# Context attention's queries: projected in their own stage, in place of a weight matrix folded ahead

## The chip, the cores and the metric

The kernel runs on the 8 cores of one Trainium2 chip, without any exchange between them. The input holds two batch elements. Four cores share one, and each of the four ends with its own 32 of the 128 rows. The time is device microseconds of the slowest core, from launch to end; the kernel before takes 277.35 us (median of 3 runs, 277.3 to 277.43).

## The reference

A perceiver of two layers: each layer adds to `x` (2 x 128 x 512) an attention over a long context `ctx_768` (2 x 2048 x 384), then a second mixing layer, then a feed-forward part. The change is in the first step of layer 1, the single-head attention over the context:

```
def _L1_xattn_ref(query, key, value, Wq, bq, Wk, bk, Wv, bv):
    q = jnp.einsum('bqd,dh->bqh', query, Wq) + bq      # query = layernorm(x), 128 x 512
    k = jnp.einsum('bkd,dh->bkh', key, Wk) + bk        # key = ctx_768, 2048 x 384
    v = jnp.einsum('bkd,dh->bkh', value, Wv) + bv
    scores = jnp.einsum('bqh,bkh->bqk', q, k)
    weights = jax.nn.softmax(scores, axis=-1)
    return jnp.einsum('bqk,bkh->bqh', weights, v)
```

No key is ever formed. With q = XN Wq + bq, the scores are (q Wk^T) ctx^T + q bk, so that a 128 x 384 matrix takes the place of the queries and the context itself that of the keys. The step just before it is layer 0's feed-forward part, a router: each row gets a gate sigmoid(XN Wg), the 64 rows of the highest gates are picked, and a small attention with 16 heads runs on them:

```
gate = jax.nn.sigmoid((token_inputs @ Wg)[..., 0])
_, idx = jax.lax.top_k(gate, C)
attn_in = jnp.take_along_axis(token_inputs, idx[..., None], axis=1)
```

## The kernel before, in words

The program is written by hand, engine by engine: each engine executes its list in the order in which it stands, and semaphores alone order the engines against one another. There is no loop over rows: 128 rows fill the partitions, and the stages follow each other (layer 0's context attention, its gated scan, the router, layer 1's context attention, its local attention, its experts). Names and lines that matter here:

- `mm` (L1171) is one TensorE product, `turn` (L1196) a transpose by the identity. A product of float32 runs as two passes, so the trace shows two matmul records for it (x8 are four products); a transpose is one. `stay_warm(n, bank)` issues n products of the identity by itself, 128 columns each, whose result nobody reads.
- `norm` is the layer norm on VectorE: `bn` (L820), `mv`, `var_eps`, `rstd` on POOL, then `XN` (L827). `turn_norm` turns XN into XT.
- The router: after the scan's output product (`gwo`, `gyt`) and its norm, VectorE sums XN by the gate weights (`gate_junk`, L1013), ScalarE takes an exponential (`ez`, L722), VectorE makes the gate `gsel` (L1017). TensorE turns it into a row for all partitions (`grow_ps`), VectorE counts ranks (`f_junk`) and makes the selection matrix `f_sel` (L1025), TensorE picks rows by it (`f_sel`, `XN`), ScalarE copies them (`f_xt`), and the queries and keys of the 64 rows follow (`fw_q`, `fw_k`).
- The folded matrix: Wq Wk^T (512 x 384) and Wq bk as a 385th column. `turn_wk` has turned Wk in the scan stage (`cw_kt`). `turn_wq` turns Wq by 16 transposes (`cw_qt`, copied by ScalarE), `fold_weights(c, heads)` makes 16 products of 128 x 385 in four banks, `take_folded` copies them (`cw_qk`, `cw_qkb`), `fold_bias` makes the row bq Wk^T (`c_bias`). These products stand at seven places between the router's own.
- Behind the router's last product (`fw_o`, `f_ot`) come the norm, `turn_norm(3, 0)` and the copy to `XT`; then 12 products of XT by `cw_qk` give the 128 x 384 matrix, ScalarE and VectorE split it into `c_qk_hi` and `c_qk_lo`, and the scores against the context follow.

TensorE's list sets the order around the change: a product that stands ahead of the router's own runs first, whatever waits behind it.

Of the kernel before, what the change touches and what calls it, by code (L numbers as in the profile page):

```python
# [19 lines left out]
ACT = mybir.ActivationFunctionType  # L20
# [4 lines left out]
P = 128  # L25
PARTS = CORES // BATCH
OWN = P // PARTS
D = 512
KD = D // P
PAIRS_OF_TILES = (slice(0, KD // 2), slice(KD // 2, KD))  # L30
KEYS = 2048
CD = 384
KC = CD // P
# [18 lines left out]
WK_BANKS = (7, 5, 1, 3)  # L52
WQT_BANKS = (6, 3, 7, 4)
GATE_BANKS = (3, 3, 7, 6)
WEIGHED_BANKS = (4, 5)
VAR_BANKS = (0, 2)
FOLD_BANKS = (5, 6, 1, 4)
MH, MDH = 16, 32
# [11 lines left out]
def perceiver_program(nc, a, out):  # L70
    ctx = ExitStack()
    with ctx:
# [8 lines left out]
        def at(name, offset, shape, dt=F32):  # L81
            return nc.alloc_sbuf_tensor_at(name, shape, dt, offset=offset)
# [3 lines left out]
        def keep(name, shape, dt=F32):  # L86
            size = 4
            for n in shape[1:]:
                size *= n
            t = at(name, cursor[0], shape, dt)  # L90
            cursor[0] += (size + 31) // 32 * 32
            assert cursor[0] <= KREG, (name, cursor[0] - KREG)
            return t
# [51 lines left out]
        c_qb = keep("c_qb", [P, 1])  # L145
        cw_qkb = keep("cw_qkb", [P, KD])
        c_max4 = keep("c_max4", [P, NCH])
# [89 lines left out]
        cw_q = at("cw_q", KREG, [P, KD, D])  # L237
        cw_kt = at("cw_kt", VREG + 24576, [P, KD, CD + 1])
        cw_qt = at("cw_qt", KREG + 8192, [P, KD, D])
        cw_qk = at("cw_qk", PREG + 43008, [P, KD, CD])  # L240
        c_bias = at("c_bias", ot_x_at, [P, CD + 1])
        cw_k = at("cw_k", PREG + 43008, [P, KC, D])
# [69 lines left out]
        def sem(name):  # L312
            return ctx.enter_context(nc.semaphore(name))
# [48 lines left out]
        CQK_PS, CQB_PS = 1, 2  # L362
        wqt_ps, wqt_done, folded_ps, folded_done, cbias_ps, cbias_done = (
            sem(n) for n in ("wqt_ps", "wqt_done", "folded_ps", "folded_done", "cbias_ps", "cbias_done"))
        cqk_hi_done, cqk_lo_done, cqb_done = (
# [27 lines left out]
        def _(sp):  # L393
# [56 lines left out]

            sp.wait_ge(folded_ps, KD)
            wide(aw_k[:, :, :], a["L1_attn_w_qkv"][:, D:2 * D], aw_in)
            wide(aw_v[:, :, :], a["L1_attn_w_qkv"][:, 2 * D:3 * D], aw_in)
            row(bias_out[:, :], a["L1_attn_b_out"], abias_in)

            sp.wait_ge(cbias_ps, 1)
            row(a_bv[:, :], a["L1_attn_b_qkv"][2 * D:3 * D], abias_in)
# [88 lines left out]
        def _(act):  # L546
# [8 lines left out]
            def copy(out_ap, in_ap, scale=1.0):  # L555
                return act.activation(out_ap, in_ap, ACT.Copy, scale=scale)  # L556

            def take_xt(count, bank):

                act.wait_ge(xt_ps, count)  # L560
                copy(XT[:, :, :], by_tile(bank, KD)).then_inc(xt_ready, 1)
# [79 lines left out]
            def take_wk(h, bank):  # L641
                act.wait_ge(wk_ps, h + 1)
                copy(cw_kt[:, h, 0:CD], PS[:, bank, 0:CD]).then_inc(wk_done, 1)
                if h == KD - 1:

                    act.wait_ge(cbias_in, 32)
                    copy(cw_kt[:, :, CD:CD + 1], c_bk[:, :].unsqueeze(2)).then_inc(wk_done, 1)

            def take_wq(h, bank):
                act.wait_ge(wqt_ps, h + 1)  # L650
                copy(cw_qt[:, h, :], PS[:, bank, :]).then_inc(wqt_done, 1)

            def take_folded(c, bank):
                act.wait_ge(folded_ps, c + 1)
                copy(cw_qk[:, c, :], PS[:, bank, 0:CD])
                copy(cw_qkb[:, c:c + 1], PS[:, bank, CD:CD + 1]).then_inc(folded_done, 1)

            take_xt(2, 2)
# [53 lines left out]
            def take_cx_hi(i):  # L712

                copy(cx_hi[:, 4 * i:4 * i + 4, :], cx[:, 4 * i:4 * i + 4, :]).then_inc(cxhi_done, 1)
# [3 lines left out]
            take_cx_hi(1)  # L718
            for h in range(KD):
                take_wq(h, WQT_BANKS[h])  # L720
            act.wait_ge(z_done, 1)
            act.activation(ez[:, :], z[:, :], ACT.Exp, scale=-1.0).then_inc(ez_done, 1)  # L722
            take_cx_hi(2)
            take_folded(0, FOLD_BANKS[0])
            take_folded(1, FOLD_BANKS[1])
            act.wait_ge(f_ps, FXT_PS)
            copy(f_xt[:, :, :, :], PS[:, 2, :].rearrange("p (k i t) -> p k i t", i=2, t=CAP)).then_inc(f_act, 1)
            act.wait_ge(f_ps, FSELT_PS)
            copy(f_selt[:, :], PS[0:CAP, 3, 0:P]).then_inc(f_act, 1)
            take_cx_hi(3)  # L730
            act.wait_ge(f_ps, FQK_PS)
# [4 lines left out]
            copy(f_v[:, :], PS[:, 6, :]).then_inc(f_act, 1)  # L736
            take_folded(2, FOLD_BANKS[2])
            act.wait_ge(f_ps, FOT_PS)
            copy(f_ot[:, :, :], by_tile(2, KD)).then_inc(f_act, 1)
            take_folded(3, FOLD_BANKS[3])  # L740


            act.wait_ge(cbias_ps, 1)
            copy(c_bias[:, :], PS[:, 5, 0:CD + 1]).then_inc(cbias_done, 1)
            take_xt(3, 0)
            act.wait_ge(c_ps, CQK_PS)
            copy(c_qk_hi[:, :, :], by_tile(2, KC)).then_inc(cqk_hi_done, 1)
# [421 lines left out]
        def _(pe):  # L1169
            def mm(bank_ap, lhsT, rhs, first, last):  # L1170
                return pe.matmul(bank_ap, lhsT, rhs, start=first, stop=last)  # L1171
# [14 lines left out]
            def tile(b, width=P):  # L1186
                return slice(b * width, (b + 1) * width)

            def stay_warm(count, bank):

                for _ in range(count):
                    mm(PS[:, bank, 0:P], ident[:, :], ident[:, :], True, True)

            def turn(out_ap, in_ap):
                n = in_ap.shape[0]
                return pe.transpose(out_ap, in_ap, ident[0:n, 0:n])  # L1196
# [253 lines left out]

            def turn_wq(h):
                for c in range(KD):
                    ins = turn(PS[:, WQT_BANKS[h], tile(c)], cw_q[:, c, tile(h)])
                ins.then_inc(wqt_ps, 1)

            def fold_weights(c, heads):

                for h in heads:
                    ins = mm(PS[:, FOLD_BANKS[c], 0:CD + 1], cw_qt[:, h, tile(c)], cw_kt[:, h, :], h == 0, h == KD - 1)
                if h == KD - 1:  # L1460
                    ins.then_inc(folded_ps, 1)

            def fold_bias():

                for h in range(KD):
                    ins = mm(PS[tile(h, OWN), 5, 0:CD + 1], c_bq[:, h:h + 1].to_broadcast([P, OWN]), cw_kt[:, h, :], True, True)
                ins.then_inc(cbias_ps, 1)

            rows_into(1)
# [5 lines left out]

            pe.wait_ge(cwq_in, 16)
            for h in range(KD):
                turn_wq(h)


            pe.wait_ge(wk_done, KD + 1)
            pe.wait_ge(wqt_done, KD)
            fold_weights(0, (0, 1, 2, 3))
            fold_weights(1, (0, 1))
            pe.wait_ge(gsel_done, 1)
            turn(PS[:, 0, 0:P], gsel[:, 0:1].to_broadcast([P, P])).then_inc(grow_ps, 1)
            fold_weights(1, (2, 3))
            fold_weights(2, (0,))
            pe.wait_ge(sel_done, 2)
# [5 lines left out]
            pe.wait_ge(fw_in, 48)  # L1495
            fold_weights(2, (1, 2))
            pe.wait_ge(f_act, FXT_DONE)
# [13 lines left out]

            pe.wait_ge(folded_done, 2)
            chosen_values((0,))
# [12 lines left out]
            chosen_values((2, 3)).then_inc(f_ps, 1)  # L1526
            fold_weights(2, (3,))
            pe.wait_ge(f_act, FEXP_DONE)
            for m in range(KD):
                ins = turn(PS[:, 0, tile(m)], f_p[:, 2 * m:2 * m + 2, :].rearrange("p i t -> p (i t)"))  # L1530
            ins.then_inc(f_ps, 1)
            fold_weights(3, (0,))
            stay_warm(1, 3)

            pe.wait_ge(folded_done, 3)
            pe.wait_ge(f_dve, FPT_DONE)
# [14 lines left out]
            pe.wait_ge(fwo_in, 16)  # L1551
            fold_weights(3, (1,))
            pe.wait_ge(f_act, FOT_DONE)
            add_product(3, lambda k: f_ot[:, k, :], lambda k: fw_o[:, k, :], KD).then_inc(f_ps, 1)


            fold_weights(3, (2, 3))
            fold_bias()
            stay_warm(1, 7)
            turn_norm(3, 0)  # L1560

            quarters = fold[:, 0:1].to_broadcast([P, P])

            pe.wait_ge(cbias_done, 1)
            pe.wait_ge(folded_done, KD)
            for d in range(KC):
                mm(PS[:, 2, tile(d)], c_bias[:, tile(d)], quarters, d == 0, False)
            mm(PS[:, 1, 0:1], quarters, c_bias[:, CD:CD + 1], True, False)
            pe.wait_ge(xt_ready, 3)
            for d in range(KC):  # L1570
                for k in range(KD):
                    ins = mm(PS[:, 2, tile(d)], cw_qk[:, k, tile(d)], XT[:, k, :], False, d == KC - 1 and k == KD - 1)
            ins.then_inc(c_ps, 1)
            for k in range(KD):
                ins = mm(PS[:, 1, 0:1], XT[:, k, :], cw_qkb[:, k:k + 1], False, k == KD - 1)
            ins.then_inc(c_ps, 1)
# [190 lines left out]
```

## Time and profile before

| | |
|---|---|
| median of 3 runs | 277.35 us (277.3 to 277.43) |
| the profiled execution's own time | 276.87 us |
| span of its slowest core (core 0) | 274.8 us |
| spans of the eight cores | 270.3 to 274.8 us |
| TensorE busy | 262.5 us (96%) |
| weight loads / VectorE / ScalarE / POOL busy | 201.4 / 126.8 / 113.6 / 26.1 us |
| TensorE's share of the chain that ended last | 87% |

The span runs from the first to the last instruction of the core; the time holds about 2 us around it. Times in the rows below are microseconds from the start of the span. "Busy" on TensorE means that a product is under way, also one that nobody waits for, so that the share of 96% tells little; what a piece of a stage costs is read from what the next instruction of another engine waited for.

### The profile page before, as it was taken

What the parts mean: (1) busy time and instruction counts of PE and PEld (TensorE: products, weight loads), DVE (VectorE), ACT (ScalarE), POOL (GpSimd) and SP (SyncE); (2) the same over time, 40 slices, a digit from 0 to 9 for tenths busy, and PEclk for the clock granted to TensorE, in tenths of its full rate; (3) what the DMA queues carried; (4) which work ended last, traced back from release to release, by engine and by line L of the source; (5) the groups of instructions that cost most, each with busy time, mean ns of one, the idle gap of its engine ahead of it and who ended that gap; (6) DMA issues with size and microseconds to landing.
All of it is one profiled execution on the core that took longest, in us unless ns stands there. A gap on an engine that the chain in (4) does not pass through costs nothing.

```text
span 274.8 us, 4234 instructions; the slowest of 8 cores (270.3 to 274.8 us)
## 1 busy us (share of the span) xinstructions
PE 262.5 (96%) x1717; PEld 201.4 (73%) x1717; DVE 126.8 (46%) x249; ACT 113.6 (41%) x248; POOL 26.1 (9%) x37
## 2 busy tenths in 40 slices
PE   7999999999999997979989989899999999999996
PEld 7778888888887886868668565556659796794662
DVE  0378253464275786565231953414331461426422
ACT  1386346364445667575225418631220430025010
POOL 1000500000000000000012000079101000200000
PEclk9999889999999999999999988999999999999999
DMA  5987100000002100981999800520008999999000
GB/s 146 286 259 195 45 0 4 1 0 2 0 0 84 69 2 6 283 292 49 285 331 301 281 15 1 193 76 0 0 3 145 316 325 293 265 253 354 5 2 12
DMA packets 24018, 35.57 MB, mean 129 GB/s; under 512 B 4192, under 2 KB 10416, under 8 KB 24000
## 3 DMA queue, kind: packets, MB, share of 16 engines
q1 hardware_dynamic: 23568, 34.52, 41.9%
q10 hardware_dynamic: 432, 0.79, 1.0%
q8 instruction: 14, 0.23, 0.3%
q14 instruction: 4, 0.03, 0.0%
HBM read 35.24 MB, written 0.07 MB: 128 GB/s over the span
## 4 chain that ended last, share of the span: by engine, by line
PE 87%; DVE 7%; ACT 3%; issue 2%; POOL 0%; DVEq 0%; POOLq 0%; ACTq 0%
PE PS L1171 76%; PE PS L1196 8%; DVE negmax L864 3%; PE PS L1708 3%; ACT probs L598 1%; ACT cw_qt L556 1%; DVE probs_t L874 1%; ACT ct_hi L556 0%; DVE ot_x L890 0%; ACT c_p L750 0%; DVE bn L820 0%; DVE c_max L1067 0%; DVE c_pt_lo L832 0%; DVE gprob_t L985 0%; DVE ct_lo L832 0%
## 5 line engine op out<-in xcount | busy, mean ns | idle before, releaser
L832 DVE TENSOR_TENSOR kst<-PS,kst 64x512 fp32r<-64x512 f32 x32 | 22.0, 689 | 24.8 <-ACT kst L556 24.2
L556 ACT ACTIVATE kst<-PS 64x512 fp32r<-64x512 f32 x32 | 19.0, 592 | 13.9 <-PE PS L1171 13.5
L488 POOL TENSOR_TENSOR rstd<-var_eps,nhalf 128x1 f32<-128x1 f32 (+1 forms) x6 | 3.3, 552 | 218.4 <-DVE var_eps L822 218.4
L598 ACT ACTIVATE probs<-PS,negmax 128x512 f32<-128x512 f32 x32 | 21.5, 685 | 4.5 <-DVE negmax L867 4.5
L1171 PEld LDWEIGHTS PS<-ident 128*128 128x128 f32 x122 | 17.5, 218 | 6.0 <-issue 4.1
L1171 PE MATMUL PS<-ident 128*128 128x128 f32 x122 | 19.4, 309 | 1.6 <-POOL ident L491 1.6
L864 DVE TENSOR_REDUCE negmax<-PS 128x1 f32<-128x1024 f32 x16 | 19.4, 1220 | 2.1 <-PE PS L1171 2.0
L1171 PE MATMUL PS<-ct_hi,wkv_hi 128*128 128x512 f32 x48 | 18.5, 406 | 0.9 <-ACT wkv_hi L556 0.6
L1171 PE MATMUL PS<-wkv_hi,ct_hi 128*128 128x512 f32 x48 | 19.1, 398 | 0.0
L1171 PE MATMUL PS<-probs_t,vx 128*64 128x128 f32 x256 | 15.7, 275 | 3.2 <-DVE ot_x L890 3.2
L1171 PE MATMUL PS<-wkv_lo,ct_hi 128*128 128x512 f32 x48 | 18.8, 392 | 0.0
L1171 PE MATMUL PS<-wkv_hi,ct_lo 128*128 128x512 f32 x48 | 18.7, 391 | 0.0
L1171 PE MATMUL PS<-ct_lo,wkv_hi 128*128 128x512 f32 x48 | 18.5, 405 | 0.0
L1171 PE MATMUL PS<-ct_hi,wkv_lo 128*128 128x512 f32 x48 | 18.3, 401 | 0.0
L1196 PE MATMUL PS<-ident,probs 128*128 128x128 f32 x128 | 17.7, 273 | 0.0
L1171 PEld LDWEIGHTS PS<-probs_t,vx 128*64 128x64 f32 x256 | 13.9, 137 | 5.0 <-issue 5.0
L1196 PEld LDWEIGHTS PS<-ident,probs 128*128 128x128 f32 x128 | 15.3, 140 | 3.1 <-ACT probs L598 0.2
L874 DVE COPY probs_t<-PS 128x512 f32<-128x512 f32 x16 | 10.9, 687 | 12.6 <-PE PS L1196 12.6
L556 ACT ACTIVATE vx<-PS 128x512 f32<-128x512 f32 x14 | 8.4, 601 | 15.8 <-PE PS L1171 15.8
L1171 PE MATMUL PS<-kst,q_hi 128*128 128x512 f32 x32 | 14.3, 448 | 0.4 <-ACT probs L598 0.4
L531 POOL TENSOR_TENSOR cx_lo<-cx,cx_hi 128x1536 fp32r<-128x1536 f32 x4 | 13.6, 3432 | 6.9 <-DVE f_gate L1029 6.9
L556 ACT ACTIVATE probs_t<-PS 128x512 f32<-128x512 f32 x16 | 9.5, 601 | 11.4 <-PE PS L1196 11.4
(306 smaller groups left out, 487.9 us busy)
## 6 DMA issues: line engine op xcount, KB each, us to landing
e_val<-in_L_ffn_values SPq DMA_DIRECT2D x4, 1024.0 KB, 13.1
cx<-in_ctx SPq DMA_DIRECT2D x1, 3072.0 KB, 17.9
ctx_in<-in_ctx SPq DMA_DIRECT2D x3, 768.0 KB, 7.8
wq_x<-in_L_xattn_Wq SPq DMA_DIRECT2D x1, 1024.0 KB, 13.4
wo_x<-in_L_xattn_Wo SPq DMA_DIRECT2D x1, 1024.0 KB, 6.9
gwv<-in_L_attn_Wv SPq DMA_DIRECT2D x1, 1024.0 KB, 8.0
gwg<-in_L_attn_Wg SPq DMA_DIRECT2D x1, 1024.0 KB, 14.7
gwo<-in_L_attn_Wo SPq DMA_DIRECT2D x1, 1024.0 KB, 15.6
```

Source lines behind the costliest of these rows:

```text
L488: pool.tensor_tensor(rstd[0:rows, :], var_eps[0:rows, :], nhalf[0:rows, :], ALU.pow).then_inc(norm_rstd, 1)
L531: pool.tensor_tensor(cx_lo[:, here, :], cx[:, here, :], cx_hi[:, here, :].bitcast(F32), ALU.subtract).then_inc(cxlo_done, 1)
L556: return act.activation(out_ap, in_ap, ACT.Copy, scale=scale)
L598: act.activation(probs[:, j, :], PS[:, j, :], ACT.Exp, bias=negmax[:, n:n + 1], accum_out=sums[:, n, j:j + 1]).then_inc(exp_done, 1)
L832: return dve.tensor_tensor(out_ap, full, high.bitcast(F32), ALU.subtract)
L864: ins = dve.tensor_reduce(negmax2[:, n, i:i + 1], PS[:, 2 * i:2 * i + 2, :], AX.XY, ALU.max, negate=True)
L874: dve.tensor_copy(probs_t[n % 3][:, j, :], PS[:, TURN_BANKS[(NCH * n + j) % len(TURN_BANKS)], :]).then_inc(pt_dve, 1)
L1171: return pe.matmul(bank_ap, lhsT, rhs, start=first, stop=last)
L1196: return pe.transpose(out_ap, in_ap, ident[0:n, 0:n])
L1708: ins = pe.matmul(PS[tile(g, OWN), bank, 0:width], lhsT(g, k), rhs(g, k), start=k == 0, stop=k == slices - 1)
```

## The change

The folded matrix goes, with all that makes and copies it: `turn_wq`, `fold_weights`, `fold_bias` on TensorE, `take_wq`, `take_folded` and the copy of `c_bias` on ScalarE. In the context attention, the queries are projected from XT (16 products of 128 columns, four to a group), ScalarE copies each group with its bias (`c_q`), and 12 products of `c_q` by the turned key weights `cw_kt` give the 128 x 384 matrix. Three calls of `stay_warm` stand where fold work stood. SyncE issues `aw_k`, `aw_v` and `bias_out` without the wait for the folded matrix, and the wait ahead of `a_bv` is for the new matrix. ScalarE's pieces of `cx_hi` move up.

```diff
             sp.wait_ge(x_done, 3)
             row(bias_v[:, :], a["L1_xattn_bv"], bias_v_in)
             wide(aw_q[:, :, :], a["L1_attn_w_qkv"][:, 0:D], aw_in)
-            sp.wait_ge(folded_ps, KD)
             wide(aw_k[:, :, :], a["L1_attn_w_qkv"][:, D:2 * D], aw_in)
             wide(aw_v[:, :, :], a["L1_attn_w_qkv"][:, 2 * D:3 * D], aw_in)
             row(bias_out[:, :], a["L1_attn_b_out"], abias_in)
-            sp.wait_ge(cbias_ps, 1)
+            sp.wait_ge(c_ps, CQK_PS)
             row(a_bv[:, :], a["L1_attn_b_qkv"][2 * D:3 * D], abias_in)
...
             take_cx_hi(0)
             take_cx_hi(1)
-            for h in range(KD):
-                take_wq(h, WQT_BANKS[h])
+            act.wait_ge(gx_ps, 1)
+            take_cx_hi(2)
             act.wait_ge(z_done, 1)
             act.activation(ez[:, :], z[:, :], ACT.Exp, scale=-1.0).then_inc(ez_done, 1)
-            take_cx_hi(2)
-            take_folded(0, FOLD_BANKS[0])
-            take_folded(1, FOLD_BANKS[1])
+            take_cx_hi(3)
             act.wait_ge(f_ps, FXT_PS)
...
             copy(f_selt[:, :], PS[0:CAP, 3, 0:P]).then_inc(f_act, 1)
-            take_cx_hi(3)
...
             copy(f_v[:, :], PS[:, 6, :]).then_inc(f_act, 1)
-            take_folded(2, FOLD_BANKS[2])
             act.wait_ge(f_ps, FOT_PS)
             copy(f_ot[:, :, :], by_tile(2, KD)).then_inc(f_act, 1)
-            take_folded(3, FOLD_BANKS[3])
-            act.wait_ge(cbias_ps, 1)
-            copy(c_bias[:, :], PS[:, 5, 0:CD + 1]).then_inc(cbias_done, 1)
             take_xt(3, 0)
+            act.wait_ge(cbias_in, 32)
+            for m in range(KD):
+                act.wait_ge(cq_ps, m + 1)
+                act.activation(c_q[:, m, :], PS[:, CQ_BANKS[m], 0:P], ACT.Identity, bias=c_bq[:, m:m + 1]
+                               ).then_inc(cq_done, 1)
             act.wait_ge(c_ps, CQK_PS)
             copy(c_qk_hi[:, :, :], by_tile(2, KC)).then_inc(cqk_hi_done, 1)
...
-            pe.wait_ge(cwq_in, 16)
-            for h in range(KD):
-                turn_wq(h)
-            pe.wait_ge(wk_done, KD + 1)
-            pe.wait_ge(wqt_done, KD)
-            fold_weights(0, (0, 1, 2, 3))
-            fold_weights(1, (0, 1))
+            stay_warm(4, 0)
             pe.wait_ge(gsel_done, 1)
             turn(PS[:, 0, 0:P], gsel[:, 0:1].to_broadcast([P, P])).then_inc(grow_ps, 1)
-            fold_weights(1, (2, 3))
-            fold_weights(2, (0,))
             pe.wait_ge(sel_done, 2)
...
             pe.wait_ge(fw_in, 48)
-            fold_weights(2, (1, 2))
             pe.wait_ge(f_act, FXT_DONE)
...
             chosen_values((2, 3)).then_inc(f_ps, 1)
-            fold_weights(2, (3,))
+            stay_warm(2, 3)
             pe.wait_ge(f_act, FEXP_DONE)
...
-            fold_weights(3, (0,))
             stay_warm(1, 3)
-            pe.wait_ge(folded_done, 3)
             pe.wait_ge(f_dve, FPT_DONE)
...
             pe.wait_ge(fwo_in, 16)
-            fold_weights(3, (1,))
             pe.wait_ge(f_act, FOT_DONE)
             add_product(3, lambda k: f_ot[:, k, :], lambda k: fw_o[:, k, :], KD).then_inc(f_ps, 1)
-            fold_weights(3, (2, 3))
-            fold_bias()
-            stay_warm(1, 7)
+            stay_warm(8, 7)
             turn_norm(3, 0)
...
+            pe.wait_ge(cwq_in, 16)
+            pe.wait_ge(wk_done, KD)
             pe.wait_ge(xt_ready, 3)
-            for d in range(KC):
-                for k in range(KD):
-                    ins = mm(PS[:, 2, tile(d)], cw_qk[:, k, tile(d)], XT[:, k, :], False, d == KC - 1 and k == KD - 1)
-            ins.then_inc(c_ps, 1)
-            for k in range(KD):
-                ins = mm(PS[:, 1, 0:1], XT[:, k, :], cw_qkb[:, k:k + 1], False, k == KD - 1)
+            def row_queries(m):
+                full_mm(PS[:, CQ_BANKS[m], 0:P], lambda k: cw_q[:, k, tile(m)], lambda k: XT[:, k, :], KD
+                        ).then_inc(cq_ps, 1)
+            def add_keys(h):
+                pe.wait_ge(cq_done, h + 1)
+                for d in range(KC):
+                    ins = mm(PS[:, 2, tile(d)], cw_kt[:, h, tile(d)], c_q[:, h, :], h == 0 and d == 0, h == KD - 1 and d == KC - 1)
+                return ins
+            row_queries(0)
+            row_queries(1)
+            add_keys(0)
+            row_queries(2)
+            add_keys(1)
+            row_queries(3)
+            add_keys(2)
+            add_keys(3).then_inc(c_ps, 1)
+            for h in range(KD):
+                ins = mm(PS[:, 1, 0:1], c_q[:, h, :], c_bk[:, h:h + 1], h == 0, h == KD - 1)
             ins.then_inc(c_ps, 1)
```

TensorE's list at the router's head, before (out, then its two operands; in brackets what it waits for; `cw_kt,cw_qt` are fold products):

```order
L1171 MATMUL PS<-gwo,gyt 128x512
L1196 MATMUL PS<-ident,cw_q 128x128 [waits cwq_in]
L1196 MATMUL PS<-ident,cw_q 128x128 x15
L1171 MATMUL PS<-cw_kt,cw_qt 128x385 [waits wqt_done,wk_done]
L1171 MATMUL PS<-cw_kt,cw_qt 128x385 x5
L1196 MATMUL PS<-ident,gsel 128x128 [waits gsel_done]
L1171 MATMUL PS<-cw_kt,cw_qt 128x385 x3
L1171 MATMUL PS<-f_sel,XN 128x128 [waits sel_done]
L1171 MATMUL PS<-f_sel,XN 128x128 x3
L1196 MATMUL PS<-ident,f_gate 64x128 [waits f_dve]
L1171 MATMUL PS<-cw_kt,cw_qt 128x385 [waits fw_in]
```

The same place in the changed kernel:

```order
L1147 MATMUL PS<-gwo,gyt 128x512
L1147 MATMUL PS<-ident 128x128 x4
L1172 MATMUL PS<-ident,gsel 128x128 [waits gsel_done]
L1147 MATMUL PS<-f_sel,XN 128x128 [waits sel_done]
L1147 MATMUL PS<-f_sel,XN 128x128 x3
L1172 MATMUL PS<-ident,f_gate 64x128 [waits f_dve]
L1147 MATMUL PS<-fw_q,f_xt 64x512 [waits f_act,fw_in]
```

Sixteen transposes and eleven fold products have left the four gaps between the scan's output and the router's queries; four idle products stand in the first of them.

TensorE's list of the changed kernel in the context attention, from the turned norm on (`XT,cw_q` are the projected queries, `c_q,cw_kt` the products by the key weights):

```order
L1172 MATMUL PS<-ident,XN 128x128 [waits xn_ready]
L1172 MATMUL PS<-ident,XN 128x128 x3
L1147 MATMUL PS<-XT,cw_q 128x128 [waits xt_ready,wk_done,cwq_in]
L1147 MATMUL PS<-XT,cw_q 128x128 x7
L1147 MATMUL PS<-c_q,cw_kt 128x128 [waits cq_done]
L1147 MATMUL PS<-c_q,cw_kt 128x128 x2
L1147 MATMUL PS<-XT,cw_q 128x128 x4
L1147 MATMUL PS<-c_bk,c_q 128x1 x4
```

The first rows of two groups and what follows them are shown; the groups alternate up to the last, and where 12 products of XT by `cw_qk` stood, 28 stand now, in a row with four waits for ScalarE's copies.

## Rows read from the trace of the kernel before

**Rows 1.** The cores: span and mean granted clock.

```profile
core 0: 274.8 us, clock 0.979
```

**Rows 2.** The chain that ended last, in the router: start, us, what.

```profile
174.09 4.12 PE PS L1171 x12
```

**Rows 3.** Timeline from the scan's output to the gate: start, us, engine, line, operation.

```profile
171.44 0.70 DVE L820 BATCH_NORM_STATS2 bn<-PS 128x6 f32<-128x512 f32 x1 [2.61 <-PE PS L1171]
...
174.09 4.12 PE L1171 MATMUL PS<-cw_kt,cw_qt 128*128 128x385 f32 x12 [0.94 <-ACT cw_qt L556]
...
175.09 0.16 DVE L1017 RECIPROCAL gsel<-ez 128x1 f32<-128x1 f32 x1
...
178.05 0.27 PE L1196 MATMUL PS<-ident,gsel 128*128 128x128 f32 x1
```

**Rows 4.** Timeline from the turned gate to the router's queries.

```profile
178.16 2.11 PE L1171 MATMUL PS<-cw_kt,cw_qt 128*128 128x385 f32 x6
...
179.12 0.54 DVE L1025 TENSOR_SCALAR f_sel<-iota_key,rank_gt,rank_eq 128x64 f32<-128x64 f32 x2
...
180.10 1.05 PE L1171 MATMUL PS<-f_sel,XN 128*128 128x128 f32 x8
...
181.10 1.46 PE L1171 MATMUL PS<-cw_kt,cw_qt 128*128 128x385 f32 x4
181.19 0.60 ACT L556 ACTIVATE f_xt<-PS 128x512 f32<-128x512 f32 x1 [0.98 <-PE PS L1171]
...
182.49 0.64 PE L1171 MATMUL PS<-fw_q,f_xt 128*64 128x512 f32 x1
```

**Rows 5.** Timeline of the router's softmax.

```profile
192.24 0.63 ACT L734 ACTIVATE f_p<-f_p 128x512 f32<-128x512 f32 x1 [5.45 <-DVE f_p L1040]
...
193.01 0.60 PE L1196 MATMUL PS<-ident,f_p 128*128 128x128 f32 x4
...
193.64 0.69 DVE L1043 COPY f_pt<-PS 128x512 f32<-128x512 f32 x1 [1.44 <-PE PS L1196]
...
194.44 1.11 PE L1171 MATMUL PS<-f_v,f_pt 64*128 64x64 f32 x16
```

**Rows 6.** Timeline: one copy of 128 x 128 with a bias; then the query matrix.

```profile
166.00 0.37 ACT L679 ACTIVATE gsig<-PS,g_nbg 128x128 f32<-128x128 f32 x1
...
205.28 0.60 ACT L556 ACTIVATE XT<-PS 128x512 f32<-128x512 f32 x1 [0.53 <-PE PS L1196]
...
205.93 2.94 PE L1171 MATMUL PS<-XT,cw_qk 128*128 128x128 f32 x24
...
208.71 0.95 PE L1171 MATMUL PS<-cw_qkb,XT 128*128 128x1 f32 x8
208.91 0.49 ACT L556 ACTIVATE c_qk_hi<-PS 128x384 fp32r<-128x384 f32 x1 [3.04 <-PE PS L1171]
```

**Rows 7.** Timeline of TensorE: the start on core 0, later idle products, cores 3 and 5.

```profile
1.59 5.79 PE L1171 MATMUL PS<-ident 128*128 128x128 f32 x28 [1.59 <-POOL ident L491]
7.22 0.60 PE L1196 MATMUL PS<-ident,ctx_in 128*128 128x128 f32 x4
...
234.99 1.95 PE L1171 MATMUL PS<-ident 128*128 128x128 f32 x16
236.77 1.08 PE L1171 MATMUL PS<-pick,XN 128*128 128x32 f32 x8
...
1.59 4.95 PE L1171 MATMUL PS<-ident 128*128 128x128 f32 x28 [1.59 <-POOL ident L491]
6.37 0.60 PE L1196 MATMUL PS<-ident,ctx_in 128*128 128x128 f32 x4
...
1.59 6.24 PE L1171 MATMUL PS<-ident 128*128 128x128 f32 x28 [1.59 <-POOL ident L491]
7.66 0.60 PE L1196 MATMUL PS<-ident,ctx_in 128*128 128x128 f32 x4
```

**Rows 8.** One stretch of core 0: busy us (x instructions) by engine, granted clock, DMA.

```profile
2.00:4.00 2.00, 2.00 (x11) 2.00 (x11) 0.00 (x0) 1.28 (x1) 0.00 (x0) 1.00 0.64 140
```

More of the change, by code:

```diff
@@ L52 @@
 WK_BANKS = (7, 5, 1, 3)
-WQT_BANKS = (6, 3, 7, 4)
 GATE_BANKS = (3, 3, 7, 6)
@@ L56 @@
 VAR_BANKS = (0, 2)
-FOLD_BANKS = (5, 6, 1, 4)
+CQ_BANKS = (4, 5, 6, 7)
 MH, MDH = 16, 32
@@ L145, in perceiver_program @@
         c_qb = keep("c_qb", [P, 1])
-        cw_qkb = keep("cw_qkb", [P, KD])
         c_max4 = keep("c_max4", [P, NCH])
@@ L237, in perceiver_program @@
         cw_q = at("cw_q", KREG, [P, KD, D])
[L238 to L241, printed above, removed]
+        cw_kt = at("cw_kt", VREG + 24576, [P, KD, CD])
+        c_q = at("c_q", ot_x_at, [P, KD, P])
         cw_k = at("cw_k", PREG + 43008, [P, KC, D])
@@ L362, in perceiver_program @@
         CQK_PS, CQB_PS = 1, 2
-        wqt_ps, wqt_done, folded_ps, folded_done, cbias_ps, cbias_done = (
-            sem(n) for n in ("wqt_ps", "wqt_done", "folded_ps", "folded_done", "cbias_ps", "cbias_done"))
+        cq_ps, cq_done = sem("cq_ps"), sem("cq_done")
         cqk_hi_done, cqk_lo_done, cqb_done = (
@@ L643, in take_wk @@
                 copy(cw_kt[:, h, 0:CD], PS[:, bank, 0:CD]).then_inc(wk_done, 1)
[L644 to L656, printed above, removed]
             take_xt(2, 2)
@@ L1449, in _ @@
             variance(1)
[L1451 to L1463, printed above, removed]
-                for h in range(KD):
-                    ins = mm(PS[tile(h, OWN), 5, 0:CD + 1], c_bq[:, h:h + 1].to_broadcast([P, OWN]), cw_kt[:, h, :], True, True)
-                ins.then_inc(cbias_ps, 1)
             rows_into(1)
@@ L1474, in _ @@
             ins.then_inc(gx_ps, 1)
-            pe.wait_ge(cwq_in, 16)
-            for h in range(KD):
-                turn_wq(h)
-            pe.wait_ge(wk_done, KD + 1)
-            pe.wait_ge(wqt_done, KD)
-            fold_weights(0, (0, 1, 2, 3))
-            fold_weights(1, (0, 1))
+            stay_warm(4, 0)
             pe.wait_ge(gsel_done, 1)
             turn(PS[:, 0, 0:P], gsel[:, 0:1].to_broadcast([P, P])).then_inc(grow_ps, 1)
-            fold_weights(1, (2, 3))
-            fold_weights(2, (0,))
             pe.wait_ge(sel_done, 2)
@@ L1509, in chosen_values @@
                 return ins
-            pe.wait_ge(folded_done, 2)
             chosen_values((0,))
@@ L1551, in _ @@
             pe.wait_ge(fwo_in, 16)
-            fold_weights(3, (1,))
             pe.wait_ge(f_act, FOT_DONE)
             add_product(3, lambda k: f_ot[:, k, :], lambda k: fw_o[:, k, :], KD).then_inc(f_ps, 1)
-            fold_weights(3, (2, 3))
-            fold_bias()
-            stay_warm(1, 7)
+            stay_warm(8, 7)
             turn_norm(3, 0)
-            quarters = fold[:, 0:1].to_broadcast([P, P])
-            pe.wait_ge(cbias_done, 1)
-            pe.wait_ge(folded_done, KD)
-            for d in range(KC):
-                mm(PS[:, 2, tile(d)], c_bias[:, tile(d)], quarters, d == 0, False)
-            mm(PS[:, 1, 0:1], quarters, c_bias[:, CD:CD + 1], True, False)
-            pe.wait_ge(xt_ready, 3)
-            for d in range(KC):
-                for k in range(KD):
-                    ins = mm(PS[:, 2, tile(d)], cw_qk[:, k, tile(d)], XT[:, k, :], False, d == KC - 1 and k == KD - 1)
-            ins.then_inc(c_ps, 1)
-            for k in range(KD):
-                ins = mm(PS[:, 1, 0:1], XT[:, k, :], cw_qkb[:, k:k + 1], False, k == KD - 1)
+            pe.wait_ge(cwq_in, 16)
+            pe.wait_ge(wk_done, KD)
+            pe.wait_ge(xt_ready, 3)
+            def row_queries(m):
[16 more added lines that the diff above has]
+                ins = mm(PS[:, 1, 0:1], c_q[:, h, :], c_bk[:, h:h + 1], h == 0, h == KD - 1)
             ins.then_inc(c_ps, 1)
```

## The prediction, made blind

> **What bounds the kernel now.** I read the cores first, then the chain of waits, then the timeline of the two stages that the change touches. The end is set by core 0 [rows 1], so the working is core 0's. The chain runs through TensorE across the router, the fold products among it [rows 2]; but the chain only steps back along the engine that was busy, and the fold products wait for nothing in the router. So I ask at each place whether the router's own next product stood behind one of them. It did, at three places. The gate was ready at 175.09 + 0.16 = 175.25, while its turn on TensorE began at 178.05, behind six fold products [rows 3]. The selection was ready at 179.12 + 0.54 = 179.66; its products began at 180.10, behind three more [rows 4]. The picked rows were copied by 181.19 + 0.60 = 181.79; the router's queries began at 182.49, behind another two [rows 4]. At the end of the router the new XT is ready at 205.88 and the query matrix follows at once, at 205.93 [rows 6]: there TensorE itself is the path, and so it stays until the scores.
>
> **What it gives back.** A released product starts 0.05 us after its input, by the step from XT to its product [rows 6]. With the fold gone:
> - The gate's turn begins at 175.30 in place of 178.05: 2.75 us.
> - The selection's products begin 0.05 behind the selection, not 0.44: 0.39 us.
> - The router's queries begin at 0.05 behind the copy, not 0.70: 0.65 us.
> - In the softmax the exponential ends at 192.87 and its turns began at 193.01 (0.09 to gain); the turned softmax ends at 194.33 and the values began at 194.44 (0.06) [rows 5]. Together 0.15 us; the `stay_warm` left there is shorter than what it replaces.
>
> Sum 3.94 us. The fold products ahead of `fw_o` and behind it lie beside a copy and a norm, and I count nothing for them. The 16 transposes of Wq lie beside the norm that begins at 171.44 [rows 3], so they count nothing either. The copies of the folded matrix lie beside ScalarE's waits. At the moved pieces of `cx_hi`, ScalarE waits for the scan's output first and has the third piece behind it well before the gate's exponential, and the fourth before the picked rows; POOL's subtraction from them starts with the gate's product, some 3 us earlier, and is needed only behind the scores. SyncE's `aw_k`, `aw_v` and `bias_out` now follow `aw_q` directly. `aw_q` itself waits for the router's last product; these weights are used after the whole context attention, so the order of the four costs nothing. `a_bv` waits for the new matrix, which comes at nearly the old time, and the next transfers wait for the scores anyway.
>
> **What it costs.** The matrix took 12 products, now 28: sixteen more, 32 passes. The 24 passes of before take 208.71 - 205.93 = 2.78 us from first start to the next group's start, 0.116 each [rows 6], so 32 cost 3.71 us, all on the path. By the 16 passes of the idle products, 236.77 - 234.99 = 1.78 us or 0.111 each [rows 7], it would be 3.55. The new wait: each group of keys waits for ScalarE's copy of its queries, and behind it on TensorE stand all later groups, the scores, and thus VectorE's maxima. A copy with a bias of this size takes 0.37 us [rows 6], and the result is ready for ScalarE 208.91 - 208.71 = 0.20 us after the next start on TensorE [rows 6], so with 0.05 for the release 0.62 us. The cover is a group of queries, 8 passes or 0.93 us, and for the last copy a group of keys, 6 passes or 0.70 us. All four are hidden, the last by 0.08. The four products for the bias column stay as they were. From below the wait costs 0, from above 4 x 0.62 = 2.5 us if no cover held; I take 0, as even the shortest cover is longer than the copy.
>
> So at an unchanged clock the change gives 3.94 and costs 3.71: -0.23 us. The profiled execution took 276.87 us and the median is 0.48 above it; on the median that is 277.12. What the router gains, the context attention pays: the fold was work for gaps, and it had outgrown them.
>
> **What the clock does with the gaps.** The gaps are now open. The scan's products end at 171.4; four idle products add 8 passes of 0.111, to 172.3. Then TensorE stands still to 175.3 (3.0 us), turns one tile, stands still for 1.6 us (178.05 to 179.66 before), does the selection and a turn, and stands still again until the copy. From 172.3 to 178.7 it works about 1.1 of 6.4 us. The trace of before has no such stretch: the longest gap in the router is 0.94 us, and the products behind it are not slow (12 passes in 4.12 us) [rows 3]. The one place where TensorE has stood still longer is the start. There, after 1.59 us without work, 28 passes of the idle product take 5.63 us up to the next instruction, 0.20 each, where the same pass takes 0.111 later [rows 7]: the lower of its two levels (1.2 of 2.4 GHz), although the clock column reads 1.00 there [rows 8], so that durations and not that column must be read. Up to its return to the higher level, the lower one cost core 0 5.63 - 28 x 0.111 = 2.5 us; core 3, the first of the eight, 4.78 - 3.11 = 1.7; core 5, the last, 3.0 [rows 7]. From below a fall costs 0, if the gaps are too short for it, as 0.94 was. From above it costs 3.0 and, if it comes ahead of the selection's eight passes, 0.9 more. The new stretch is nearer to the start than to a gap of 0.94, so I take the fall, at 2.3 us, the middle of the cores' 1.7 and 3.0; the router's eight query products and the value products behind them follow each other without a wait and should bring the clock back, as the idle products did at the start.
>
> The Trainium skill (TensorE: Matmul & The Clock Gate, section Why this matters for your kernels) tells to leave no long idle gaps between bursts of products, as the clock goes back to half behind one; by this rule the result is 279.4, by the row of 0.94 us alone 277.1, and no run so far shows a fall within the kernel.
>
> **Forecast:** 277.35 - 0.23 + 2.3 = 279.4 us, slower. Chance 0.50; its own range is 278.3 to 280.7.
>
> **Rivals.**
> - The clock holds. For it: the longest of the new gaps, 3.0 us, is broken by a turn, the second by the selection, and nothing in the trace shows a fall after a start. Against: the stretch is five sixths empty. It decides at the eight passes of the selection: if they take about 1.05 us as before [rows 4] and the first pair of the router's queries 0.64, there is no fall. Then 277.1, with bounds of 0.6 either way (passes of 0.111 give 276.96; 0.1 us more at each of three releases and the last copy uncovered by some tenths give 277.7). Chance 0.38: of it 0.15 faster, 0.20 the same, 0.03 slower.
> - The router gains nothing, since something other than the fold holds it, and the 3.71 us stay: 277.35 + 3.71 = 281.1. For it: the chain shows TensorE alone there [rows 2]. Against: the three inputs stood ready 0.4 to 2.8 us [rows 3, 4]. Chance 0.05.
> - The clock holds, but TensorE waits for ScalarE's copies of the queries at every group: up to 277.1 + 2.5 = 279.6. For it: the last copy is covered by 0.08 us only. Against: the other three have 0.3 us to spare. Chance 0.07.
>
> **How the numbers follow.** About 0.2% (0.55 us) is what a measurement of this kernel can tell from no change. Slower is 0.50 + 0.03 + 0.05 + 0.07 = 0.65, the same 0.20, faster 0.15. The range runs from 276.7, near the lower end of the case where the clock holds, to 280.7, the forecast's 2.3 replaced by 3.0 and a half of the selection's 0.9 and a little of the copies; outside lie the rival at 281.1, the worst fall and a few hundredths of a faster result.
>
> **What would show it.** After the change, the gate's turn should begin within 0.1 us of the gate, some 4 us after the scan's output; the selection's eight passes should take 1.7 to 2 us in place of 1.05 and the first pass of `fw_q` well over its 0.64, and passes later in the router the old time. From XT's end to the copy of `c_qk_hi` it should be 3.03 + 3.71 = 6.7 us, with no wait of TensorE for `c_q`. The forecast is wrong if those passes keep their old time, or if the gate's turn still waits; the sum at an unchanged clock is wrong if the stretch from the scan's norm to `c_qk_hi`, less what slow passes take, moves by more than 0.6 us.

## The result, and the profile after

The changed kernel takes 279.46 us (median of 17 runs, 277.95 to 281.41), the kernel before 277.19 in the same comparison (17 runs, 274.42 to 277.95): a ratio of 1.0086, 95% interval 1.0047 to 1.0125, some 2.4 us slower. The forecast was 279.4. The profiled execution took 278.03 us.

The cores, span and mean granted clock, against [rows 1]:

```profile
core 0: 275.9 us, clock 0.977
...
core 5: 272.5 us, clock 0.991
```

Core 0 is longer by only 1.1 us, but the kernel before reached the scan's norm 1.59 us later on it (171.44 [rows 3] against 169.85 below): there core 0 had run at 0.81 of the clock from 27 to 42 us too (both kernels did so on this core for some 15 us ahead of the router). So the stage is compared by itself. From the norm behind the scan (`bn`) to the copy of the query matrix (`c_qk_hi`) it takes 210.13 - 169.85 = 40.28 us, before 208.91 - 171.44 = 37.47 [rows 3, 6]: **2.81 us more**. Behind it the time is the same: from that copy to the end of the span 65.77 us, before 65.89.

The timeline of core 0 in the router (start, duration, engine, line, operation, in brackets the idle time before), against [rows 3, 4]:

```profile
169.65 1.05 PE L1147 MATMUL PS<-ident 128*128 128x128 f32 x8
169.85 0.70 DVE L796 BATCH_NORM_STATS2 bn<-PS 128x6 f32<-128x512 f32 x1 [2.53 <-PE PS L1147]
...
173.50 0.16 DVE L993 RECIPROCAL gsel<-ez 128x1 f32<-128x1 f32 x1
173.72 0.32 PE L1172 MATMUL PS<-ident,gsel 128*128 128x128 f32 x1 [3.02 <-DVE gsel L993]
...
174.84 0.54 DVE L1001 TENSOR_SCALAR f_sel<-iota_key,rank_gt,rank_eq 128x64 f32<-128x64 f32 x2
...
175.43 2.08 PE L1147 MATMUL PS<-f_sel,XN 128*128 128x128 f32 x8 [1.39 <-DVE f_sel L1001]
...
177.54 0.60 ACT L550 ACTIVATE f_xt<-PS 128x512 f32<-128x512 f32 x1 [2.88 <-PE PS L1147]
178.03 0.26 ACT L550 ACTIVATE f_selt<-PS 64x128 f32<-64x128 f32 x1
178.28 1.09 PE L1147 MATMUL PS<-fw_q,f_xt 128*64 128x512 f32 x1 [0.56 <-ACT f_selt L550]
...
180.87 1.06 PE L1147 MATMUL PS<-fw_q,f_xt 128*64 128x512 f32 x1
...
182.20 0.59 PE L1147 MATMUL PS<-fw_q,f_xt 128*64 128x512 f32 x1
...
183.71 0.60 ACT L550 ACTIVATE f_qk<-PS 128x512 f32<-128x512 f32 x1 [5.42 <-PE PS L1147]
```

Read the brackets on TensorE first: 3.02, 1.39 and 0.56 us idle, each ended by the router's own input, with no fold work between. The gate's turn begins 0.06 us behind the gate and 3.87 behind `bn`, before 6.61 [rows 3]: 2.74 us come back. The selection begins 0.05 behind `f_sel`, before 0.44 [rows 4]. Then read the durations: the selection's eight passes take 2.08 in place of 1.05, the first queries 1.09 and 1.06 in place of 0.64 and 0.59, and at 182.20 they are at 0.59. Those passes ran at half speed.

The windows of the same stretch: length, busy us (x instructions) of PE, PEld, DVE, ACT and POOL, granted clock, DMA:

```profile
172.00:173.00 1.00, 0.00 (x0) 0.00 (x0) 0.89 (x3) 0.00 (x0) 0.00 (x0) 1.00 0.37 55
173.00:174.00 1.00, 0.28 (x1) 0.13 (x1) 0.36 (x4) 0.92 (x2) 0.00 (x0) 1.00 0.61 172
174.00:175.00 1.00, 0.04 (x1) 0.00 (x0) 0.80 (x5) 0.65 (x1) 0.00 (x0) 1.00 0.96 344
175.00:176.00 1.00, 0.57 (x2) 0.57 (x3) 0.62 (x3) 0.00 (x0) 0.26 (x1) 0.50 1.02 395
...
181.00:182.00 1.00, 1.00 (x6) 0.34 (x4) 0.00 (x0) 0.00 (x0) 1.00 (x1) 0.59 0.00 0
182.00:183.00 1.00, 1.00 (x6) 0.32 (x4) 0.00 (x0) 0.00 (x0) 1.00 (x2) 1.00 0.00 0
```

The granted clock (third column from the right) goes to 0.50, the lower level, behind the empty stretch, stays there for some 6.8 us, and comes back while TensorE works. It does so on all eight cores, on core 5 for the shortest time (3.4 us). The Trainium skill (TensorE: Matmul & The Clock Gate, section Why this matters for your kernels) warns of long idle gaps between bursts for this reason; this trace agrees, with 0.50 where the kernel before had 1.00 at the same steps.

The query matrix, against [rows 6]:

```profile
202.81 0.60 ACT L550 ACTIVATE XT<-PS 128x512 f32<-128x512 f32 x1 [6.99 <-PE PS L1172]
203.55 2.02 PE L1147 MATMUL PS<-XT,cw_q 128*128 128x128 f32 x16 [0.78 <-ACT XT L550]
...
208.53 1.56 PE L1147 MATMUL PS<-c_q,cw_kt 128*128 128x128 f32 x12
208.74 0.37 ACT L720 ACTIVATE c_q<-PS,c_bq 128x128 f32<-128x128 f32 x1 [1.20 <-PE PS L1147]
...
209.93 0.95 PE L1147 MATMUL PS<-c_bk,c_q 128*128 128x1 f32 x8
210.13 0.49 ACT L550 ACTIVATE c_qk_hi<-PS 128x384 fp32r<-128x384 f32 x1 [1.02 <-PE PS L1147]
```

From its first product to the start of the bias column it takes 209.93 - 203.55 = 6.38 us, before 2.78 [rows 6]: 3.60 more. The last group of key products has no bracket, and no other has one: TensorE did not wait for any copy of `c_q`.

The chain of waits, against [rows 2], where it stood on TensorE alone (start, us, what):

```profile
173.50 0.17 DVE gsel L993
173.68 0.04 issue
173.72 0.34 PE PS L1172
...
174.84 0.55 DVE f_sel L1001 x2
175.38 0.04 issue
175.43 2.09 PE PS L1147 x8
```

It now passes through the router's own steps on VectorE, ScalarE and POOL. On the chips of the experiments most executions, of the kernel before too, had some cores at 0.81 of the clock for a long stretch, so the spans below are of the single cores whose mean granted clock was at least 0.98.

### The profile page after: what moved, and what is told of

It is laid out like the page before. It is cut to its first block, busy times and chain, and to the rows that moved or that the text cites. A ratio compares the mean times of both kernels' runs of the same rounds, so it can differ in the third digit from the quotient of the medians.

```text
span 275.9 us, 4214 instructions; the slowest of 8 cores (272.5 to 275.9 us)
## 1 busy us (share of the span) xinstructions
PE 256.8 (93%) x1711; PEld 199.5 (72%) x1711; DVE 126.8 (46%) x249; ACT 110.4 (40%) x238; POOL 26.1 (9%) x37
## 4 chain that ended last, share of the span: by engine, by line
PE 74%; issue 12%; DVE 9%; ACT 3%; POOL 1%; DVEq 0%; POOLq 0%; ACTq 0%
PE PS L1147 64%; PE PS L1172 7%; DVE negmax L840 3%; PE PS L1658 3%; ACT probs L592 1%; DVE probs_t L850 1%; POOL gprob_t L517 1%; POOL rstd L482 1%; DVE XN L803 1%; DVE bn L796 1%; ACT ct_hi L550 0%; DVE ot_x L866 0%; ACT c_p L726 0%; DVE gate_junk L989 0%; DVE c_pt_lo L808 0%
## 5 line engine op out<-in xcount | busy, mean ns | idle before, releaser
L1147 PEld LDWEIGHTS PS<-ident 128*128 128x128 f32 x148 | 21.2, 218 | 6.6 <-issue 4.9
L1147 PE MATMUL PS<-ident 128*128 128x128 f32 x148 | 23.1, 307 | 1.6 <-POOL ident L485 1.6
L1147 PE MATMUL PS<-ct_lo,wkv_hi 128*128 128x512 f32 x48 | 17.9, 394 | 0.0
L1147 PE MATMUL PS<-ct_hi,wkv_lo 128*128 128x512 f32 x48 | 17.7, 390 | 0.0
```

## The experiments

Two questions were open. First, is it the clock that turns a balance near zero into a loss, and if so, does the one long gap ahead of the gate's turn bring the fall (theory A) or does any of the sparse places suffice (theory B)? Second, do gain and cost have the sizes of the sum? All spans, with the kernel before on the same chip:

| kernel | cores counted | mean span, us | against before |
|---|---|---|---|
| before, first chip | 46 | 270.38 | |
| all gaps filled | 34 | 270.66 | +0.28 |
| first gap filled | 34 | 271.61 | +1.23 |
| later gaps filled | 26 | 271.42 | +1.04 |
| projection added, fold kept | 32 | 274.16 | +3.78 |
| before, second chip | 86 | 270.24 | |
| no projection, gaps filled | 32 | 266.86 | -3.38 |
| three quarters folded | 96 | 268.71 | -1.53 |
| the change | 40 | 272.21 | +1.97 |

By the spread of the single spans a difference is uncertain by 0.2 to 0.4 us (95%).

**All gaps filled.** The change, with idle products up to each of the three inputs:

```diff
-            stay_warm(4, 0)
+            stay_warm(16, 0)
             pe.wait_ge(gsel_done, 1)
             turn(PS[:, 0, 0:P], gsel[:, 0:1].to_broadcast([P, P])).then_inc(grow_ps, 1)
+            stay_warm(6, 7)
             pe.wait_ge(sel_done, 2)
...
+            stay_warm(2, 7)
             pe.wait_ge(fw_in, 48)
             pe.wait_ge(f_act, FXT_DONE)
```

> The changed kernel with its gaps filled by idle products: 16 in place of 4 behind the scan's output, 6 behind the gate's turn, 2 ahead of the router's queries; all beside waits, so the list's other work starts when it did. Theory (the loss is the fallen clock, the sum at an unchanged clock is 0): the granted clock stays at 1.00 from the scan's output to the router's end on all cores, the selection's eight passes take about 1.05 us in place of 2.08, the first router query to the copy f_qk 3.7 us in place of 5.43, and the time is 277.0 us, between 276.4 and 277.7, a ratio to the kernel before of 0.997 to 1.002. Rival (the 16 added products and their waits cost more than the router gains, the clock aside): about 278.5 or more, ratio 1.004 or above, with the stretch from the scan's norm to c_qk_hi longer than 37.5 us even at clock 1.00.

Timeline of its core 0:

```profile
166.96 0.70 DVE L796 BATCH_NORM_STATS2 bn<-PS 128x6 f32<-128x512 f32 x1 [2.08 <-PE PS L1147]
...
170.84 0.32 PE L1172 MATMUL PS<-ident,gsel 128*128 128x128 f32 x1 [0.34 <-DVE gsel L993]
...
172.55 1.16 PE L1147 MATMUL PS<-f_sel,XN 128*128 128x128 f32 x8
...
174.49 0.61 PE L1147 MATMUL PS<-fw_q,f_xt 128*64 128x512 f32 x1 [0.22 <-ACT f_selt L550]
...
178.18 0.60 ACT L550 ACTIVATE f_qk<-PS 128x512 f32<-128x512 f32 x1 [3.68 <-PE PS L1147]
...
198.01 2.02 PE L1147 MATMUL PS<-XT,cw_q 128*128 128x128 f32 x16 [0.78 <-ACT XT L550]
...
204.39 0.95 PE L1147 MATMUL PS<-c_bk,c_q 128*128 128x1 f32 x8
204.59 0.49 ACT L550 ACTIVATE c_qk_hi<-PS 128x384 fp32r<-128x384 f32 x1 [1.02 <-PE PS L1147]
```

The clock stays at 1.00 through the router on all eight cores. The selection takes 1.16 and the first queries 0.61. From `bn` to `c_qk_hi` it is 204.59 - 166.96 = 37.63 us, 0.16 more than before and 2.65 less than in the change, whose work for the result is the same. So the emptiness, and nothing else in the change, cost those 2.65: 0.91 between the selection's start and the copy of the picked rows (177.54 - 175.43 = 2.11 against 1.20 here), 1.74 between the first queries and their copy (5.43 against 3.69).

**First gap filled.** Only `stay_warm(16, 0)` of the three edits.

> Only the first gap filled (16 idle products in place of 4); the gaps of 1.4 and 0.6 us behind it stay. Theory A (the long first gap is what lets the clock fall): clock 1.00 throughout, 277.0 us as with all gaps filled, ratio 0.997 to 1.002. Theory B (any mostly empty stretch does, wherever it lies): the clock still falls behind the gate's turn on some cores, the router's queries start at 0.85 per pass there, ratio 1.004 to 1.01.

Timeline of TensorE on its core 0:

```profile
167.28 3.73 PE L1147 MATMUL PS<-ident 128*128 128x128 f32 x32
171.36 0.32 PE L1172 MATMUL PS<-ident,gsel 128*128 128x128 f32 x1 [0.34 <-DVE gsel L993]
173.06 1.16 PE L1147 MATMUL PS<-f_sel,XN 128*128 128x128 f32 x8 [1.38 <-DVE f_sel L1001]
...
175.00 1.09 PE L1147 MATMUL PS<-fw_q,f_xt 128*64 128x512 f32 x1 [0.67 <-ACT f_selt L550]
...
178.30 0.59 PE L1147 MATMUL PS<-fw_q,f_xt 128*64 128x512 f32 x1
```

The same place on its core 5:

```profile
171.85 1.81 PE L1147 MATMUL PS<-f_sel,XN 128*128 128x128 f32 x8 [1.39 <-DVE f_sel L1001]
```

The longest gap left is 1.38 us on core 0, and there the selection is still quick. Yet the queries behind it run at half speed; the granted clock falls on seven of the eight cores, between 172 and 175, for about 3.4 us. On cores 3, 5 and 6 it falls already in the selection, whose eight passes take 1.48 to 1.81 us there, before the second gap. Theory A is refuted. The Trainium skill (TensorE: Matmul & The Clock Gate, section Why this matters for your kernels) warns of long gaps; here gaps of 1.38 and 0.67 us were enough, on those three cores the first of them, and the measurement decides.

**Later gaps filled.** The two other edits, with the first gap as in the change.

> The first gap as in the change (4 idle products, then 3.0 us of nothing), the two later ones filled with 6 and 2. Theory A: the first gap alone lets the clock fall, on all cores or most, and the later idle products run slow themselves: ratio 1.006 to 1.011, the selection's passes at about 2.1 us. Theory B: a stretch with one turn and six products behind the first gap is enough work on some cores, so that the clock falls on some and not on others: ratio 1.000 to 1.006.

Timeline of TensorE on its core 7:

```profile
171.35 0.48 PE L1172 MATMUL PS<-ident,gsel 128*128 128x128 f32 x1 [3.02 <-DVE gsel L993]
171.62 2.77 PE L1147 MATMUL PS<-ident 128*128 128x128 f32 x12
```

The gate's turn itself takes 0.48 where it took 0.32, and twelve idle passes 2.77, 0.23 each: here the fall begins at the end of the first gap, on all eight cores between 170.4 and 171.7 (on core 6 only during the turn, which takes 0.34 there). On seven of them it is over before 176, on core 7 at 177.2. In other executions some cores show a mean clock of 0.998 or more, so that no fall of that length was in them. Theory B stands: each place is enough by itself on most cores. Within one and the same kernel the cores show what the fall costs: with only the first gap filled, the 6 counted cores with a mean clock of 0.998 or more took 270.57 us and the other 28 took 271.84; with the later gaps filled, 9 took 270.13 and 17 took 272.09. Cores without the fall are as fast as the kernel before. Against all gaps filled, the mean spans are 0.95 and 0.76 us longer, about half of the 1.7 us that the fall costs in the change (below).

**Projection added, fold kept.** The kernel before, with the context attention of the change; the folded matrix is still made, and not used.

```diff
-            act.wait_ge(cbias_ps, 1)
-            copy(c_bias[:, :], PS[:, 5, 0:CD + 1]).then_inc(cbias_done, 1)
             take_xt(3, 0)
+            act.wait_ge(cbias_in, 32)
+            for m in range(KD):
+                act.wait_ge(cq_ps, m + 1)
+                act.activation(c_q[:, m, :], PS[:, CQ_BANKS[m], 0:P], ACT.Identity, bias=c_bq[:, m:m + 1]
+                               ).then_inc(cq_done, 1)
...
-                    ins = mm(PS[:, 2, tile(d)], cw_qk[:, k, tile(d)], XT[:, k, :], False, d == KC - 1 and k == KD - 1)
...
+            row_queries(0)
+            row_queries(1)
+            add_keys(0)
...
```

> The cost alone: the kernel before with all its fold products and copies where they were, but the folded matrix is not used (only the copy of its bias row is left out); the query matrix comes from 16 + 12 products as in the change. Theory: the clock stays at 1.00, the router takes what it took before, and from the first product behind XT to the copy c_qk_hi it takes 3.7 us more than before: 277.2 + 3.7 = 280.9 us, ratio 1.0134, between 1.012 and 1.015. Rival (the copies of the queries hold TensorE at each group): up to 2.5 us more, ratio 1.016 to 1.022, with waits for c_q in TensorE's list. Rival (the projection lies partly beside other work): ratio under 1.01.

Timeline of its core 0:

```profile
202.21 2.02 PE L1176 MATMUL PS<-XT,cw_q 128*128 128x128 f32 x16 [0.78 <-ACT XT L558]
...
208.59 0.95 PE L1176 MATMUL PS<-c_bk,c_q 128*128 128x1 f32 x8
```

Again 6.38 us, and a clock of 0.999 or 1.000 on every core. The cost by itself is 3.78 us of span; the sum had 3.71.

**No projection, gaps filled.** The first experiment, with the projection left out: the key weights multiply XT in place of the projected queries, so that the output is not the reference's.

```diff
-                pe.wait_ge(cq_done, h + 1)
                 for d in range(KC):
-                    ins = mm(PS[:, 2, tile(d)], cw_kt[:, h, tile(d)], c_q[:, h, :], h == 0 and d == 0, h == KD - 1 and d == KC - 1)
+                    ins = mm(PS[:, 2, tile(d)], cw_kt[:, h, tile(d)], XT[:, h, :], h == 0 and d == 0, h == KD - 1 and d == KC - 1)
...
-            row_queries(0)
-            row_queries(1)
...
```

> The gain alone: all gaps filled as in the first experiment, and the projection of the queries left out (the key weights multiply XT itself, so that 12 products stand behind XT as before; the output is not the reference's). Theory: the router gives back 3.8 us (2.74 at the gate's turn, 0.4 at the selection, 0.56 at the router's queries, 0.1 in the softmax) less 0.2 for products that start 0.14 us behind what they wait for: about 3.6 us less than before on cores whose clock stays at 1.00, 266.8 us of span where before has 270.35, ratio 0.986 to 0.988. Rival (the router is held by something else than the fold): less than 2 us.

Timeline of its core 0:

```profile
197.98 2.92 PE L1142 MATMUL PS<-XT,cw_kt 128*128 128x128 f32 x24 [0.78 <-ACT XT L550]
...
200.73 0.95 PE L1142 MATMUL PS<-c_bk,XT 128*128 128x1 f32 x8
```

269.54 us (4 runs), ratio 0.9876 (0.985 to 0.9902); 3.38 us less span. The matrix takes 200.73 - 197.98 = 2.75 us, before 2.78 [rows 6]. This is the router's gain by itself, of which the sum had 3.94.

**Three quarters folded.** If the fold had outgrown its gaps, fewer products in them should keep most of both sides. Three of the four hidden quarters are folded (12 products, placed 3, 2, 1, 1, 1, 1, 1 and 2), the fourth is projected and multiplied by the key weights: seven products more in the context attention.

```diff
-            for h in range(KD):
+            for h in range(FOLDED):
                 turn_wq(h)
...
-            fold_weights(0, (0, 1, 2, 3))
-            fold_weights(1, (0, 1))
+            fold_weights(0, (0, 1, 2))
             pe.wait_ge(gsel_done, 1)
...
-            fold_weights(1, (2, 3))
-            fold_weights(2, (0,))
+            fold_weights(1, (0, 1))
             pe.wait_ge(sel_done, 2)
...
-            fold_weights(2, (1, 2))
+            fold_weights(1, (2,))
             pe.wait_ge(f_act, FXT_DONE)
...
+            full_mm(PS[:, 7, 0:P], lambda k: cw_q[:, k, tile(FOLDED)], lambda k: XT[:, k, :], KD).then_inc(cq_ps, 1)
...
+            pe.wait_ge(cq_done, 1)
+            for d in range(KC):
+                ins = mm(PS[:, 2, tile(d)], cw_kt[:, FOLDED, tile(d)], c_q[:, :], False, d == KC - 1)
```

> The kernel before with three of the four hidden quarters folded (12 fold products in place of 16, placed so that the gate's turn waits for three and the selection for two) and the fourth projected in the context attention: 4 + 3 products more there. Theory (a fold product costs 0.69 us where no gap is left for it, a product behind XT 0.23): the router gains about 2.7 us of its 3.9, the context attention pays 7 x 0.23 = 1.6 us: 1.1 us less than before, ratio 0.996, between 0.993 and 0.998, clock 1.00 in the router. Rival (the gaps hold fewer fold products than counted, or the copy of the fourth quarter's queries is on the path): ratio 0.999 or above.

Timeline of its core 2:

```profile
167.01 0.70 DVE L825 BATCH_NORM_STATS2 bn<-PS 128x6 f32<-128x512 f32 x1 [2.08 <-PE PS L1176]
...
171.19 0.27 PE L1201 MATMUL PS<-ident,gsel 128*128 128x128 f32 x1
171.29 1.46 PE L1176 MATMUL PS<-cw_kt,cw_qt 128*128 128x385 f32 x4
172.85 1.16 PE L1176 MATMUL PS<-f_sel,XN 128*128 128x128 f32 x8
...
174.70 0.64 PE L1176 MATMUL PS<-fw_q,f_xt 128*64 128x512 f32 x1
...
198.24 1.16 PE L1176 MATMUL PS<-XT,cw_q 128*128 128x128 f32 x8
...
202.78 0.49 ACT L559 ACTIVATE c_qk_hi<-PS 128x384 fp32r<-128x384 f32 x1 [3.07 <-PE PS L1176]
```

It is faster than both: ratio 0.9929 (0.989 to 0.9968) to the kernel before, 1.53 us less span, and 3.50 less than the change on the same chip. The gate's turn begins 4.18 us behind `bn`, 2.43 earlier than before [rows 3]; the selection and the queries begin as they do without any fold. From its first product to `c_qk_hi` the matrix takes 4.54 us against 2.98 before [rows 6], 1.56 more. And no core fell to 0.50 in the router, where real work stands in each gap. From `bn` to `c_qk_hi` it is 35.77 us, 1.70 less than before.

**The change once more**, on the chip of the last two experiments, with no edit.

> The changed kernel itself once more, on the chip of the other two. Theory: on every core the granted clock falls to 0.50 between the scan's output and the router's queries and is back before the router's values; cores without another dip take 1.3 to 3.0 us more than in the kernel before, 271.6 to 273.4 us where before has 270.35. Rival: cores on which it does not fall are as fast as before, which would put the loss on chance rather than on the gaps.

1.97 us more span than before, and in the profiled execution the clock is at 0.50 on all eight cores, from 169.8 to 171.9 on, for some 6.8 us on each core. Over the cores counted the loss goes with the clock: the 9 with a mean of 0.99 or more took 271.13 us, the 31 below it 272.52; none had 0.998. The loss and the fall are not of one chip.

## Why the prediction was right, and where its steps were off

- **The router's gain.** Right for the gate's turn (2.74 against 2.75) and the selection's start (0.39). The queries begin 0.14 behind the copy, not 0.05, so 0.56 in place of 0.65. The softmax gave 0.08 in place of 0.15: from its exponential to the values 191.89 - 189.77 = 2.12 us, before 2.20 [rows 5]. And at the two places that the sum put at nothing or at 0.05, `fw_o` and the first product of XT, the start is 0.14 behind the copy (`f_ot` ends at 195.82, `fw_o`'s product begins at 195.96), where it was 0.05: 0.18 lost. The step that failed is "a released product starts 0.05 us after its input": the row from XT to its product had TensorE still at work when the copy ended. With smaller changes at the turns and the selection (1.16 for eight passes in place of 1.05), the gain alone is 3.38 us, not 3.94.
- **The matrix.** 3.60 in the trace and 3.78 of span where it was added alone, against 3.71; no wait for the copies, as the working of their covers had it.
- **The net at an unchanged clock** was put at -0.23. With the gaps filled it is +0.16 in the stage and +0.28 by the spans: off by 0.4 to 0.5, and on the other side of zero. The two terms so nearly cancel that the sign was beyond the sum; its bounds of 0.6 held. The two parts measured alone add up to 3.78 - 3.38 = +0.40, which agrees with +0.28 within the uncertainty.
- **The clock.** The fall was put at 2.3 us and is 2.65 on core 0. It came ahead of the selection there, so the 0.9 that the working kept as an upper bound came in full (0.91), while the queries lost 1.74, about the least of the starts [rows 7]. Core 0 is one of the cores with the long fall. Over all cores counted the fall costs 1.97 - 0.28 = 1.7 us of span, each against its own chip's kernel before.
- **The sum.** So the balance at an unchanged clock was put some 0.5 us too low, and the fall, over all cores, some 0.6 too high. Over all cores the two errors cancel: the difference of the medians is 2.27 us, the forecast's 2.05. On core 0, from which the sum was worked out, both terms were too low, and the stage grew by 2.81 us where -0.23 + 2.3 makes 2.07. That the time was met to 0.1 us, with 17 executions between 277.95 and 281.41, is luck; its direction and its cause are shown by the filled gaps.
- **The rivals.** "The clock holds" fell with the selection's 2.08. "The router gains nothing" fell with the gate's turn at 3.87 behind `bn`. The waits for ScalarE's copies did not come: no bracket stands at a product of `c_q`.

## What to carry to other kernels

Work that fills the gaps of a chain of small steps also holds the clock: when it is taken out, put idle products (or, better, a smaller piece of the real work) up to the moment at which each input comes, in every gap, for filling the longest one alone did not do here. Ask of such filler how much of it stands in front of a ready step: 16 fold products were too many, with none the clock fell, 12 were faster than both. And weigh the two sides each by itself, for a gain of 3.4 and a cost of 3.8 say little as their difference.

## What was not expected of the hardware

- A fall to half the clock did not need the gap of 3.0 us: with none above 1.4 us left it came on seven of eight cores, on four behind gaps of 1.38 and 0.67 us with eight passes between, on three behind the first of these alone. Counted from `bn`, it began up to 2.2 us apart on the cores of one execution (3.1 to 5.3 us behind `bn` in the change once more), and it lasted about 3.4 us on some and about 6.8 on others, even with TensorE at work from the gate's turn on (core 7 with the later gaps filled). What sets its start and its length was not settled.
- A product for which TensorE stands idle starts 0.14 us behind ScalarE's copy (XT ends at 202.81 + 0.60 = 203.41, its product begins at 203.55), but 0.05 or 0.06 behind a result of VectorE, or behind a copy that ends while TensorE still works, as in the kernel before [rows 6].
- The clock column shows the fall here (0.50), though at the kernel's start passes of 0.20 us stood beside 1.00 [rows 8].
